# A fused Flamingo block: norms, casts and clips of the first half moved from VectorE to ScalarE and GpSimd, key planes made in portions

### Which function is being tuned?

```python
x = x + tanh(g_xattn[0]) * softmax_attention(ctx, ctx, layernorm(x))     # 128 channels as tokens
x = x + tanh(g_ffn[0])   * int8_swiglu(layernorm(x))                     # below
x = x + tanh(g_xattn[1]) * windowed_attention(layernorm(x), ctx)         # 8 heads, window 16
x = x + tanh(g_ffn[1])   * ffn(x)                                        # up, relu**2, down, experts, layernorm

# int8_swiglu: x in bf16; per row
q, scale = clip(round(xs / scale)), max(abs(xs)) / 127     # xs = x * inv_gate, x * inv_up
inter = clip(silu(gate) * up, -10, 10).astype(bf16)        # then quantised in the same way, times w_down
# windowed_attention: q = Wq x + bq, k = Wk ctx + bk, v = Wv ctx + bv; each position sees 16 neighbours
```

### Which lines change?

- The norm of tile a after the first attention (`x1` to `xb`): DVE's bn_stats, aggregation and normalisation go; ACT makes the sum, the squares and the normalised tile (`sum_b`, `square_b`, `normalise_b`), POOL the small terms between them (`mean_b`, `deviation_b`). `normalise_b` stands at the start of ACT's next step.
- The clip `inter` and its product with `ii` (`xsi`) go from DVE to POOL, one step earlier. The casts `qi`, `qg`, `qu` go from DVE to ACT.
- The query projection takes `x2` itself; POOL scales the weights by the row factor (`wqs`), and the mean's part becomes a bias by one more matmul of one column and one small activation. DVE's `xn2` goes.
- POOL makes the eight planes of `kz0` as 3 and 5, with `query_weights` between, and those of `kz1` as 4, 2 and 2, with the clip, the scaling, `mean_b` and `deviation_b` between.

```diff
--- before.py
+++ after.py
@@ -264,13 +266,13 @@
 
 
 
-            prod, xsi, qi, xn2 = uact, gact, inter, xs[1]
+            prod, xsi, qi = uact, gact, inter
+            wqs, qbias = simp, small_a[:, 4:5]
             qsb = sb("qsb", [P, D])
             kz = sb("kz", [P, HEADS, UP])
             top = [sb(f"top{p}", [P, HEADS]) for p in range(2)]
             shifted = [sb(f"shifted{p}", [P, HEADS, SPAN]) for p in range(2)]
             probsT = [sb(f"probsT{p}", [P, HEADS, 2, SUB]) for p in range(2)]
-            spare = sb("spare", [P, 1])
             rden = sb("rden", [P, 2, 4])
             pvn = sb("pvn", [P, 4, 2, HD])
             oc = [sb(f"oc{p}", [P, D]) for p in range(2)]
@@ -369,11 +372,27 @@
 
             @block.gpsimd
             def _(pool):
-                def rstd(g, n, count):
-                    pool.wait_ge(S[f"var_{g}"], count)
-                    pool.tensor_tensor(stats[n][:, 15:16], stats[n][:, 14:15], half[:], ALU.pow) \
-                        .then_inc(S[f"rstd_{g}"], 1)
-
+                def query_weights(t):
+
+                    pool.wait_ge(S["var_c"], t + 1)
+                    pool.tensor_tensor(sc[:, 15:16], sc[:, 14:15], half[:], ALU.pow).then_inc(S["rstd_c"], 1)
+                    pool.wait_ge(S["rstd_c"], t + 1)
+                    pool.wait_ge(S["context_done"], min(t + 3, T))
+                    pool.tensor_scalar(wqs[:], wq[:], sc[:, 15:16], 1.0, ALU.mult, ALU.mult).then_inc(S["wqs_ready"], 1)
+
+                def mean_b(t):
+                    pool.wait_ge(S["b_sum"], t + 1)
+                    pool.tensor_tensor(sb_[:, 1:2], sb_[:, 0:1], neg_inv[:], ALU.mult).then_inc(S["b_mean"], 1)
+
+                def deviation_b(t):
+                    pool.wait_ge(S["b_square"], t + 1)
+                    pool.tensor_tensor(sb_[:, 3:4], sb_[:, 2:3], pos_inv[:], ALU.mult).then_inc(S["b_order"], 1)
+                    pool.wait_ge(S["b_order"], 3 * t + 1)
+                    pool.tensor_tensor(sb_[:, 4:5], sb_[:, 3:4], epsc[:], ALU.add).then_inc(S["b_order"], 1)
+                    pool.wait_ge(S["b_order"], 3 * t + 2)
+                    pool.tensor_tensor(sb_[:, 5:6], sb_[:, 4:5], half[:], ALU.pow).then_inc(S["b_order"], 1)
+                    pool.wait_ge(S["b_order"], 3 * t + 3)
+                    pool.tensor_tensor(sb_[:, 6:7], sb_[:, 1:2], sb_[:, 5:6], ALU.mult).then_inc(S["b_ready"], 1)
 
 
                 def mean_a(t):
@@ -406,24 +424,22 @@
                         for n, inv in enumerate((ig, iu)):
                             if positive(b * 2 - 1 + n):
                                 pool.wait_ge(S["qx_ready"], b * 2 - 1 + n)
-                            if n and positive(d):
-                                pool.wait_ge(S["q_done"], d)
                             pool.tensor_tensor(xs[n][:], xb[:], inv[:], ALU.mult).then_inc(S["xs_ready"], 1)
                     if live(a + 1, T):
                         mean_a(a + 1)
                     if DD:
                         pool.wait_ge(S["y_read"], d + 1)
                         pool.tensor_tensor(x2[p][:], x2[p][:], x1[p][:], ALU.add).then_inc(S["x2_ready"], 1)
-                        rstd("c", 2, d + 1)
-
                         pool.wait_ge(S["k_copied"], d + 1)
-                        if isinstance(d, int) and d == 0:
+                        if d == 0:
                             pool.wait_ge(product_stored, 16 * KL)
                         if C:
                             pool.wait_ge(S["s_done"], c * NB + 5)
                         if positive(d):
                             pool.wait_ge(S["kz1_ready"], HEADS * d)
-                        masks(0, KH, "kz0_ready")
+                        masks(0, KH, "kz0_ready", range(0, 3))
+                        query_weights(d)
+                        masks(0, KH, "kz0_ready", range(3, HEADS))
                     if live(a + 1, T):
                         deviation_a(a + 1)
                     if B:
@@ -432,14 +448,27 @@
                         if positive(b):
                             pool.wait_ge(S["inter_ready"], b)
                         pool.tensor_tensor(prod[:], gact[:], uact[:], ALU.mult).then_inc(S["prod_ready"], 1)
-                    if A:
-                        rstd("b", 1, a + 1)
                     if DD:
-
                         if C:
                             pool.wait_ge(S["s_done"], c * NB + NB)
                         pool.wait_ge(S["kz0_ready"], HEADS * (d + 1))
-                        masks(KH, UP, "kz1_ready")
+                        masks(KH, UP, "kz1_ready", range(0, 4))
+                    if B:
+                        pool.wait_ge(S["silu_ready"], b + 1)
+                        if positive(b):
+                            pool.wait_ge(S["qiT_done"], b)
+                        pool.tensor_scalar(inter[:], sig[:], LIMIT, -LIMIT, ALU.min, ALU.max) \
+                            .then_inc(S["inter_ready"], 1)
+                        pool.wait_ge(S["inter_ready"], b + 1)
+                        pool.tensor_tensor(xsi[:], inter[:], ii[:], ALU.mult).then_inc(S["xsi_ready"], 1)
+                    if A:
+                        mean_b(a)
+                    if DD:
+                        masks(KH, UP, "kz1_ready", range(4, 6))
+                    if A:
+                        deviation_b(a)
+                    if DD:
+                        masks(KH, UP, "kz1_ready", range(6, HEADS))
 
                 steps(T, LAG, step)
                 src, hi, lo, stage = fc1_pieces[-1]
@@ -469,12 +498,35 @@
                     act.activation(xn[:], xin[q][:], ACT.Identity, bias=sa[:, 6:7], scale=sa[:, 5:6]) \
                         .then_inc(S["xn_ready"], 1)
 
+
+                def sum_b(t, q):
+                    act.wait_ge(S["x1_ready"], t + 1)
+                    if positive(t):
+                        act.wait_ge(S["b_ready"], t)
+                        act.wait_ge(S["xs_ready"], 2 * t)
+                        act.wait_ge(S["xb_ready"], t)
+                    act.activation(xb[:], x1[q][:], ACT.Identity, accum_out=sb_[:, 0:1]).then_inc(S["b_sum"], 1)
+
+                def square_b(t, q):
+                    act.wait_ge(S["b_mean"], t + 1)
+                    act.wait_ge(S["b_sum"], t + 1)
+                    act.activation(xb[:], x1[q][:], ACT.Square, bias=sb_[:, 1:2], accum_out=sb_[:, 2:3]) \
+                        .then_inc(S["b_square"], 1)
+
+                def normalise_b(t, q):
+                    act.wait_ge(S["b_ready"], t + 1)
+                    act.wait_ge(S["b_square"], t + 1)
+                    act.activation(xb[:], x1[q][:], ACT.Identity, bias=sb_[:, 6:7], scale=sb_[:, 5:6]) \
+                        .then_inc(S["xb_ready"], 1)
+
                 def step(i, p, turn):
                     (a, b, d, c, e), (A, B, DD, C, E) = tiles_of(i)
                     if isinstance(i, int) and i == 0:
                         sum_a(0, 0, 1)
                         square_a(0, 0)
                         normalise_a(0, 0)
+                    if B:
+                        normalise_b(b, 1 - p)
                     for s in range(NB):
                         if isinstance(i, int) and i == T + LAG - 1 and s == 1:
                             act.wait_ge(fc1_in, 16 * len(fc1_pieces))
@@ -502,6 +554,9 @@
                             act.wait_ge(S["xsi_scale"], d + 1)
                             act.activation(xsi[:], xsi[:], ACT.Identity, bias=roundc[:], scale=small_b[:, 10:11]) \
                                 .then_inc(S["xsi_rounded"], 1)
+                        if DD and s == 1:
+                            act.wait_ge(S["xsi_rounded"], d + 1)
+                            act.activation(qi[:], xsi[:], ACT.Identity, bias=unroundc[:]).then_inc(S["qi_ready"], 1)
                         if DD and s == 2:
                             act.wait_ge(S["qiT_done"], d + 1)
                             if positive(d):
@@ -512,6 +567,8 @@
                             act.wait_ge(S["sim_max"], a + 1)
                             if positive(a):
                                 act.wait_ge(S["context_done"], a)
+                            if positive(d):
+                                act.wait_ge(S["q_done"], d)
                             act.activation(simp[:], big1[:, 0:P], ACT.Exp, bias=small_a[:, 1:2], scale=P ** -0.5,
                                            accum_out=small_a[:, 2:3]).then_inc(S["sim_exp"], 1)
                         if B and s == 3:
@@ -519,6 +576,11 @@
                             for n in range(2):
                                 act.activation(xs[n][:], xs[n][:], ACT.Identity, bias=roundc[:],
                                                scale=small_b[:, 4 + n:5 + n]).then_inc(S["xs_rounded"], 1)
+                                act.wait_ge(S["xs_rounded"], 2 * b + n + 1)
+                                if positive(2 * b - 1 + n):
+                                    act.wait_ge(S["qT_done"], 2 * b - 1 + n)
```

(75 more changed lines are left out.)

### What did one profiled run look like?

The page is one execution under the profiler, slowest core; times in us unless marked ns, Lnnn a source line. Parts: engine busy times, 40 slices in busy tenths (PEclk is TensorE's granted clock), DMA queues, the critical chain, the costliest instruction groups (busy, mean ns, idle before and its releaser), DMA issues.

```text
span 1631.0 us, 33051 instructions
## 1 busy us (share of the span) xinstructions
PE 1477.2 (91%) x13458; PEld 925.4 (57%) x13458; DVE 839.0 (51%) x1782; ACT 482.8 (30%) x719; POOL 456.6 (28%) x538
## 2 busy tenths in 40 slices
PE   6578899999999998838999999999999999999995
PEld 3334555554555544315667676666676666666763
DVE  1358999999999998654543131141131311412202
ACT  1344444455544533222541211212112121021110
POOL 1156666555666665301210000000000000000100
PEclk9789999999999998858999999999999999999998
DMA  9322333333333222145641002011010010110101
GB/s 355 119 89 81 97 98 98 104 98 99 109 98 112 77 67 61 49 145 157 209 138 63 16 0 77 0 39 39 0 64 13 10 68 0 39 39 0 52 1 39
DMA packets 94845, 123.11 MB, mean 75 GB/s; under 512 B 13328, under 2 KB 71696, under 8 KB 94736
## 3 DMA queue, kind: packets, MB, share of 16 engines
q1 hardware_dynamic: 86672, 99.76, 19.4%
q10 hardware_dynamic: 8064, 21.85, 3.5%
HBM read 84.86 MB, written 18.87 MB: 64 GB/s over the span
## 4 chain that ended last, share of the span: by engine, by line
PE 46%; DMA 3%; DVE 3%; ACT 2%; issue 1%; POOL 0%; POOLq 0%; DVEq 0%; SPq 0%; ACTq 0%
PE ub L1350 23%; PE yb L1367 22%; PE xbank L1310 1%; DMA x_tiles<-in_up_w 1%; DMA inv_up_or_beta<-in_up_w 1%; PE lb L1330 1%; DVE down_lo L1193 1%; DMA inv_gate_or_gamma<-in_up_w 1%; DVE xT L1186 0%; ACT hT L1129 0%; DVE st L1154 0%; DVE hT L1226 0%; ACT hf L1125 0%; ACT rl L1121 0%; DMA inv_up_or_beta<-in_ln_beta 0%
## 5 line engine op out<-in xcount | busy, mean ns | idle before, releaser
L1226 DVE TENSOR_TENSOR hT<-hf,hT 128x512 bf16<-128x512 f32 x80 | 59.8, 747 | 538.3 <-ACT hT L1129 538.3
L1350 PE MATMUL ub<-xT,up_hi 128*128 128x256 bf16 x2048 | 254.9, 273 | 0.0
L1367 PE MATMUL yb<-down_hi,hT 128*128 128x512 bf16 x1024 | 254.4, 379 | 0.0
L1350 PEld LDWEIGHTS ub<-xT,up_hi 128*128 128x128 bf16 x2048 | 200.4, 98 | 36.9
L396 POOL TENSOR_SCALAR kz<-kp,headmask 128x528 f32<-128x528 f32 (+1 forms) x256 | 197.2, 792 | 0.0
L1121 ACT ACTIVATE rl<-ub 128x512 f32<-128x512 f32 x64 | 38.1, 595 | 450.8 <-PE ub L1350 450.8
L1367 PEld LDWEIGHTS yb<-down_hi,hT 128*128 128x128 bf16 x1024 | 99.0, 98 | 103.7
L906 PE MATMUL pvbank<-vbd,probsT 128*32 128x68 f32 x4096 | 95.7, 232 | 47.1 <-DVE pvn L613 36.7
L1350 PE MATMUL ub<-xT,up_lo 128*128 128x256 bf16 x1024 | 132.7, 273 | 0.0
L1367 PE MATMUL yb<-down_lo,hT 128*128 128x512 bf16 x512 | 131.4, 379 | 0.0
L906 PEld LDWEIGHTS pvbank<-vbd,probsT 128*32 128x32 f32 x4096 | 74.6, 111 | 81.1 <-issue 64.6
(11 more groups left out here) (201 smaller groups left out, 2314.6 us busy)
## 6 DMA issues: line engine op xcount, KB each, us to landing
vbd<-vt SPq DMA_DIRECT2D x512, 34.0 KB, 1.9
x_tiles<-x_scratch SPq DMA_DIRECT2D x32, 512.0 KB, 3.3
x_tiles<-in_x SPq DMA_DIRECT2D x16, 512.0 KB, 3.8
ctxa<-in_ctx SPq DMA_DIRECT2D x16, 512.0 KB, 4.4
ctxT<-in_ctxT SPq DMA_DIRECT2D x16, 512.0 KB, 4.2
ctxc<-in_ctx SPq DMA_DIRECT2D x16, 512.0 KB, 3.5
x_scratch<-x3o ACTq DMA_DIRECT2D x16, 512.0 KB, 2.7
out<-x_tiles ACTq DMA_DIRECT2D x16, 512.0 KB, 2.6
```

Source lines behind the costliest of these rows:

```text
L1226: dve.tensor_tensor(hT[s][:, 1, :], hf[:], hT[s][:, 0, :], ALU.subtract).then_inc(S["hid_lo"], 1)
L1350: ins = pe.matmul(ub[:, c % 2, W2 * b:W2 * b + W2], w[wa][:, k, c0 + P * b:c0 + P * b + P], xT[xa][:, k, :], start=(q == 0 and k == 0), st ...
L1367: ins = pe.matmul(yb[:, j, HALF * h:HALF * h + HALF], hT[c % 2][:, xa, W2 * b + P * j:W2 * b + P * j + P], w[wa][:, k0 + b, HALF * h:HALF ...
```

### How fast was the old version?

| | |
|---|---|
| time, median of 3 runs | 1634.73 us (1631.48 to 1640.84) |
| profiled execution: its time, its span | 1632.74 us, 1631.0 us |
| busy in the span | PE 1477.2, DVE 839.0, ACT 482.8, POOL 456.6 us |
| 300 to 450 us (full steps): busy of 150 us | PE 139.1, DVE 141.7, ACT 73.6, POOL 95.1 us; granted clock 0.98 |
| the same 150 us: blocks of the windowed softmax (transposes of probsT) | 33, that is 36.4 us for a step of eight |
| 560 to 680 us (the end of the first half): busy of 120 us | PE 106.2, DVE 103.5, ACT 43.1, POOL 72.4 us |
| 680 to 1631 us (second half): busy of 951 us | PE 889.3, DVE 282.1 us |

### Faster or slower?

| | before | after |
|---|---|---|
| time, median of 20 runs each | 1634.64 us (1630.56 to 1640.84) | 1640.12 us (1632.49 to 1647.68) |
| profiled execution: its time, its span | 1632.74, 1631.0 us | 1640.27, 1638.2 us |

The account below looks back on a forecast made before the run. The cycle from x2 through xsg to the next x2 was expected to set the step: about 1.2 us won in each of 12 full steps (14 us), plus 5 in the emptying steps; 1634.7 less 19 is about 1616 us, range 1588 to 1642.

Parts of the forecast that it names:

- the direction: Whole kernel: faster 0.60, within 0.5% 0.22, slower 0.18.
- TensorE allows little: Steady steps: TensorE stays busy about 34 of 36.4 us, so only some 2.4 us a step can be won.
- the cycle: Steady steps, x2 to xsg to next x2: 21.7 plus 14.0 us, step about 35.7 instead of 36.4 to 37.2.
- the two casts: Steady steps, between xsg and next x2: two VectorE casts of about 0.68 us each go, 15.4 becomes 14.0 us.
- the emptying steps: Steps where the next tile's long chain is absent: about 5 us more won.
- The way it could end slower: ScalarE, waiting in order for mean_b and deviation_b, delays exponentials and xnT's copy: step grows 1.5 us, about 1653 us; slower 0.18.

### Why was the prediction wrong?

The prediction said 1616 us (1588 to 1642), faster by 19 us; the kernel took 1640.1 us against 1634.6, slower by 0.3%. The time lies in the range, which reaches 7 us above the time before, but the direction does not hold.

**The main cause.** The change puts the sum of x1 on ScalarE ahead of the query tile qsb, and the first scores of the next step on TensorE wait for qsb. In each steady step TensorE stood 1.7 us for it, where it had stood 0.4 us. With nothing but the sum moved behind qsb the kernel took 1616.0 us instead of 1640.1 and the wait fell to 0.7 us; with another ScalarE pass of the same length put in the sum's old place it took 1634.5 us, and the wait was 1.6 us again. The place of the sum is thus worth 24 us, more than the whole gain forecast. This wait took the place of the one for VectorE's pvn, a small tile that VectorE makes for each block of the windowed attention (2.2 us a step), which the change does remove. So VectorE's relief of 7 us a step (350.6 to 281.4 us busy in 372) shortened the step by 0.2 us, from 37.24 to 37.07.

**What was right: TensorE allows little.** The prediction put the most that a step can lose at 2.4 us, from TensorE's busy time (139.1 of 150 us is 33.8 of 36.4, so it is rather 2.6). The best variant of the change, with the sum behind qsb, lost 1.84 us a step against the kernel before. The limit was in fact wider, since busy time hides the clock. In both kernels most steps had about 3.4 us at 1.2 GHz; full-rate work is 372 less 26.2 us idle less 13.7 us lost to the clock, 33.3 us in a step of 37.24, before. With the sum behind qsb, where the clock never fell, it is (372 less 20.2) / 372 of 35.40 us, 33.5. With 33.1 us in the changed kernel, a step is TensorE's 33.1 to 33.5 us, plus its waits, plus what the lower clock adds. With part of the VectorE work of the kernel before made narrow, that is left out on most columns, and nothing put in its place, the kernel took 1615.2 us: TensorE stood no less (2.90 us a step against 2.62), and the clock alone, which no longer fell, gave the 1.0 us a step.

**The step that failed: the cycle.** The prediction took the cycle from the sum x2 through GpSimd to xsg (its product of the normalised x1 with inv_gate) and on to the next x2 for the one that sets the step, 21.7 us and then 14.0, and had no term for TensorE's wait for qsb in it. The first part came even earlier, at 20.95 us; the second took 16.1. With nothing but the sum moved behind qsb the two parts took 20.7 and 14.7 us, so the sizes forecast were near, and the missing term is what the place of the sum costs TensorE: 0.8 us a step of longer idle time and 1.2 us of the lower clock that followed it. A smaller error is that the two casts did not leave the cycle: ScalarE makes them in it, in 1.15 us each instead of VectorE's 0.68. That GpSimd's chain does not set the step of the changed kernel is shown twice. With the extra ScalarE pass, xsg came 0.9 us later after x2 than in the changed kernel, and the step was 0.35 us shorter. With 2 us of GpSimd's key planes taken away the kernel took 1639.3 us, no less; GpSimd only stood longer for VectorE and ScalarE, and TensorE still stood 1.7 us for qsb. That the variant with the sum behind qsb took the 1616 us of the forecast is in part luck: its gain is 18 us in the ten steps and 4 before them, and nothing in the emptying steps, where 5 were forecast.

**The way it could end slower.** The prediction named ScalarE's order as the danger, for 1653 us: waiting there for GpSimd's terms of the norm would hold back the exponentials and the copy of xnT. The place was right; the reason and the victim were not. ScalarE stood only 0.3 us a step for those terms; it was the pass itself, put ahead of qsb, that cost. (Once the sum is moved, TensorE's longest wait ends with ScalarE's copy of xnT, 0.9 us a step.) The wait for qsb was listed for the kernel before as TensorE's second wait, 1.5 us in 150 us, and the diff puts one pass of 1.05 us, an accumulator read of 0.19 and a bias of 0.25 right ahead of it. From the start of the sum to the start of qsb that makes 1.33 us, as much as the 1.3 us by which the wait grew; the prediction did not make this sum.

**The emptying steps.** 5 us were forecast as won there; the profiled execution lost 6.0 (138.4 us against 132.4 from the last steady step to the second half), which is most of the 7.2 us by which its span grew. The cause is not isolated. What speaks for the sum here too: the last one still stands ahead of qsb in the first step of this stretch. The two variants that have no pass there took 133.0 and 130.9 us, and the one with short key planes, which keeps the sum there, took 136.4. TensorE's waits for the DMA copies of the values (vbd) in the stretch were 10.4 us before, 15.7 after, 14.1 with the short planes, and 10.7 and 12.2 in the two without. These are single profiled executions.

**What else was tried.** The norm put back on VectorE, with the rest of the change kept, took 1638.9 us, because VectorE then stood 2.5 us a step for GpSimd's pow; with the pow earlier it took 1633.7, because VectorE then stood 1.8 us a step for the scaled tile that GpSimd makes behind four key planes. In each, ScalarE was not what TensorE stood for longest. Between the changed kernel and the one with the sum behind qsb the work is the same, so its position in an engine's order, not its amount, made their 24 us. The Trainium skill, "Perfetto Trace Analysis", section "Optimizing Scalar/DVE Operations", says that moving some work to ScalarE or GpSimd may make sense where VectorE is saturated; this case's trace agrees that it relieves VectorE, 94% to 76% busy, and shows that it gains 1.84 us a step or 0.17, by where one pass of 1.05 us stands.

### What carries over to other kernels?

Before moving work onto an engine with much idle time, list what that engine hands to the bottleneck and look up the wait for each of these, however small; whatever is put ahead of one of them is added to that wait, and whatever is put behind it may be free. Where two engines are both over nine tenths busy, set the other's idle time, and what its clock loses after it, as the most that relief of the one can give: here 2.6 and 1.4 us a step, of which the best variant won 1.84. To find the cause, move one instruction in the order and leave its work alone: that tells order from amount.

### What did the runs show of the hardware?

- TensorE's clock fell to 1.2 GHz for about 3.4 us in most steady steps of the kernels before and after, 0.3 to 1.6 us after the end of an idle stretch of 1.7 to 2.2 us. A like idle stretch of 2.2 us at 389.7 us in the kernel before left the clock at 2.4 GHz, and so did three of the ten of 1.7 us in the kernel after, so the idle stretch alone does not decide it. With the sum behind qsb (idle stretches of 1.0 us) no fall occurred from 220 to 592 us, nor with VectorE's work made narrow (1.5 us in every step). Of the 1.67 us a step that moving the sum won, PE's shorter idle time is 0.8 us and the clock 1.2 us; its work at full rate reads 0.35 us longer there, which no run explains.
- A narrower VectorE instruction can take longer. The cast qi took 1.29 us on average at 512 columns and 1.85 us at 64, as it ended with GpSimd's running product (415.54 and 415.49 us). The Trainium skill, "SBUF — State Buffer", section "Who interferes with whom", says that VectorE in a two-port mode and GpSimd exclude each other for a whole instruction, by who comes first; the trace agrees, the cast started 0.34 us after the product and ended 0.05 us after it, though no trace shows in which mode it ran.
- Casts of 128 x 1024 from f32 to bf16 took 1.15 us on ScalarE and 0.65 to 0.68 us on VectorE; a clip of 128 x 512 took 0.61 us on GpSimd and 0.79 us on VectorE.
